# Layer 1 of a four-layer kernel: three state steps moved into the scan loop, chunks taken from the middle outwards

### What does this kernel compute?

```python
xs = jnp.stack([xf, xf[..., ::-1], xt, xt[..., ::-1]], axis=1)
dbc = jnp.einsum('bkcl,krc->bkrl', xs, x_proj_w)
dlt, b, c = (dbc[:, :, :R], dbc[:, :, R:R + N], dbc[:, :, R + N:])
...
dA = dlt[..., None] * A_log[None, :, :, None, :]
phi = jnp.exp(-jnp.cumsum(dA, axis=3))
dbx = dlt[..., None] * jnp.swapaxes(b, 2, 3)[:, :, None] * xs[..., None]
h = phi * jnp.cumsum(dbx / (phi + 1e-12), axis=3)
y = jnp.einsum('bkdln,bknl->bkdl', h, c) + Ds[None, :, :, None]
...
ys = (y1 + y2 + y3 + y4).reshape(Bs, E, Hs, Ws)
```

### What does the change do?

The state recursion is split: steps 0 to 3 stay ahead of the branch, steps 4 to 6 go into the first loop, one at each of its first three turns. The first loop takes the chunks in the order 3, 4, 2, 5, 1, 6, 0, 7, because the states of the middle chunks exist first. Each state matmul raises the semaphore by itself, so ScalarE and VectorE wait for their own one. The turned rows go out by pairs of chunks that are not neighbours after the first two pairs. C is rounded at turn 6 instead of 8 and its low part made at turn 8 instead of 10. The wait for the stacks moves behind the branch, ahead of the first `gram`, and the preparation of constants on VectorE moves behind all mask products. The other branch, which this run doesn't take, is adapted and left out here.

```diff
--- before.py
+++ after.py
@@ -400,6 +400,12 @@
 
         gates = (pc[:, :], px[0:EB, :])
 
+        def turned_pair(buf, n):
+
+
+            a, b = INWARD[n:n + 2]
+            return buf[:, a:b + 1:b - a, :]
+
         def kv_bank(c):
             p, o = (pb, pc)[c // 4], c // 2 % 2 * HL + c % 2 * 2 * C
             return p[:, o:o + 2 * C]
@@ -415,6 +421,8 @@
 
         pool_sum, sel_psum = rows(24, 1, C), (pb, pc, pa)
 
+        INWARD = [3, 4, 2, 5, 1, 6, 0, 7]
+        BEFORE = 4
         LAST = [(1, 0), (2, 0), (2, 1), (1, 1)]
         PIECES = [(slice(0, 256), slice(0, 256)), (slice(256, HL), slice(HL, HL + 256)), (slice(HL, L), slice(HL, L))]
         C1 = [(m, p, h) for h in range(2) for m, p in ((0, pa), (1, pc), (2, pb))]
@@ -499,9 +507,12 @@
 
             def turned_rows():
 
-                for c, n in ((0, 4), (4, 2), (6, 2)):
-                    sp.wait_ge(ev["w_o"], (c + n) // 2)
-                    sp.dma_start(turn_dram.rearrange("a h c e -> (a h) c e")[:, c:c + n, :], y_wh[:, c:c + n, :]).then_inc(ev["out_rows"], 16)
+                to = turn_dram.rearrange("a h c e -> (a h) c e")
+                sp.wait_ge(ev["w_o"], 2)
+                sp.dma_start(to[:, 2:6, :], y_wh[:, 2:6, :]).then_inc(ev["out_rows"], 16)
+                for n in (4, 6):
+                    sp.wait_ge(ev["w_o"], n // 2 + 1)
+                    sp.dma_start(turned_pair(to, n), turned_pair(y_wh, n)).then_inc(ev["out_rows"], 16)
                 sp.wait_ge(ev["out_rows"], 16 * (4 + 3))
                 for a in range(4):
                     by_row = turn_dram[a].rearrange("(n h) c e -> (h c) n e", n=NCH)
@@ -726,22 +737,22 @@
                 pe.wait_ge(ev["d_ex"], TURNS)
                 mm(pb[0:1, 0:TURNS], KC["k_tri"][:, 127:128], dsum, start=True, stop=True).then_inc(ev["ds_sum"], 1)
 
+                keep_warm(3, pa[:, HL:L])
+                pe.wait_ge(ev["d_v"], TURNS)
+                for k in range(BEFORE):
+                    next_states(k)
+
+            def next_states(k):
+
                 hp = pb[:, HL:HL + E]
-                for k in range(NCH - 1):
-                    for odd in range(2):
-                        c = NCH - 1 - k if odd else k
+                for odd in range(2):
+                    c = NCH - 1 - k if odd else k
+                    for turn in range(2):
                         if k:
-                            pe.wait_ge(ev["h_hs"], 2 * k - 1 + odd)
-                            pe.wait_ge(ev["h_hv"], 2 * k - 1 + odd)
-                        else:
-                            keep_warm(3 - 3 * odd, pa[:, HL:L])
-
-                            pe.wait_ge(ev["d_v"], TURNS)
-                        for turn in range(2):
-                            d, i = 2 * turn + odd, turn * NCH + c
-                            last = mm(hp[Q * d:Q * d + Q, :], XB[:, i, E + Q * odd:E + Q * odd + Q], VT[:, i, odd, :],
-                                      start=(k == 0), stop=True, skip_group_check=True)
-                        last.then_inc(ev["h_mm"], 1)
+                            pe.wait_ge(ev[("h_hs", "h_hv")[turn]], 2 * k - 1 + odd)
+                        d, i = 2 * turn + odd, turn * NCH + c
+                        mm(hp[Q * d:Q * d + Q, :], XB[:, i, E + Q * odd:E + Q * odd + Q], VT[:, i, odd, :],
+                           start=(k == 0), stop=True, skip_group_check=True).then_inc(ev["h_mm"], 1)
 
             def gate_products():
 
@@ -751,20 +762,21 @@
                             .then_inc(ev["z_mm"], 1)
 
             def flat_scan():
-                def gram(c):
-
-                    if c >= 2:
-
-                        pe.wait_ge(ev["w_gm"], c - 1)
+                def gram(n):
+
+                    c = INWARD[n]
+                    if n >= 2:
+
+                        pe.wait_ge(ev["w_gm"], n - 1)
                     for b in range(2):
-                        o = c % 2 * HL + b * 2 * CH
+                        o = n % 2 * HL + b * 2 * CH
                         last = mm(pc[:, o:o + 2 * CH], chunk(B_stack[b], c), C_stack[:, b, :, c * CH:(c + 1) * CH], start=True, stop=True)
                     last.then_inc(ev["w_g"], 1)
 
-                def chunk_rows(t, c, y):
+                def chunk_rows(t, n, c, y):
 
                     g = GM[c]
-                    mm(y, g[:, 0, t, :], VT[:, t * NCH + c, 0, :], start=(c % 2 == 0), stop=False, skip_group_check=True)
+                    mm(y, g[:, 0, t, :], VT[:, t * NCH + c, 0, :], start=(n % 2 == 0), stop=False, skip_group_check=True)
                     mm(y, chunk(T_c, c), HS[t][:, c, :], start=False, stop=False, skip_group_check=True)
                     mm(y, g[:, 1, t, :], VT[:, t * NCH + c, 1, :], start=False, stop=t == 1, skip_group_check=True).then_inc(ev["w_r"], 1)
 
@@ -774,24 +786,27 @@
                     if c % 2:
                         last.then_inc(ev["y_tr"], 1)
 
+                pe.wait_ge(ev["bc_in"], 256)
                 gram(0)
-
-                pe.wait_ge(ev["h_hs"], 2 * (NCH - 1))
-                pe.wait_ge(ev["h_hv"], 2 * (NCH - 1))
-                pe.wait_ge(ev["flag"], 1)
+                gram(1)
+
+                for n, c in enumerate(INWARD):
+                    if 0 < n < NCH - 1:
+                        gram(n + 1)
+                    if BEFORE + n < NCH - 1:
+                        next_states(BEFORE + n)
+                    if n % 2 == 0:
+
+                        pe.wait_ge(ev["h_hs"], 2 * BEFORE + n)
+                        pe.wait_ge(ev["h_hv"], 2 * BEFORE + n)
+                        if n >= 4:
+                            pe.wait_ge(ev["w_o"], n // 2 - 1)
+                    o = n // 2 % 2 * HL + n % 2 * E
+                    pe.wait_ge(ev["w_gm"], n + 1)
+                    chunk_rows(1, n, c, px[:, o:o + E])
 
                 for c in range(NCH):
-                    if c + 1 < NCH:
-                        gram(c + 1)
-                    if c >= 4:
-                        if c % 2 == 0:
-                            pe.wait_ge(ev["w_o"], c // 2 - 1)
-                    o = c // 2 % 2 * HL + c % 2 * E
-                    pe.wait_ge(ev["w_gm"], c + 1)
-                    chunk_rows(1, c, px[:, o:o + E])
-
-                for c in range(NCH):
-                    chunk_rows(0, c, y_row(c))
+                    chunk_rows(0, c, c, y_row(c))
                 pe.wait_ge(ev["w_o"], NCH // 2)
                 gate_products()
                 pe.wait_ge(ev["y_in"], 64)
...
@@ -966,7 +982,6 @@
                 layer1_in()
 
                 pe.wait_ge(ev["flag"], 2)
-                pe.wait_ge(ev["bc_in"], 256)
                 flat = pe.value_load(flag_i[0:1, 0:1], min_val=0, max_val=1)
                 with pe.If(flat):
                     flat_scan()
@@ -1093,11 +1108,11 @@
                     act.wait_ge(ev["proj"], h + 3)
                     fn(T_c[0:64, cs], pb[0:64, cs], ACT.Identity, bias=KC["k_mark"][0:64, 1:2]).then_inc(ev["bc_nat"], 1)
                 for i in range(TURNS):
-                    if i in (0, 8):
-
-                        act.wait_ge(ev["bc_nat"], i // 4 + 2)
-                        act.wait_ge(ev["bc_wh"], i // 4 + 4)
-                        fn((B_split, C_split)[i // 8][0].bitcast(F32R), (T_b, T_c)[i // 8], ACT.Copy).then_inc(ev["bc_hi"], 1)
+                    if i in (0, 6):
+
+                        act.wait_ge(ev["bc_nat"], i // 3 + 2)
+                        act.wait_ge(ev["bc_wh"], i // 3 + 4)
+                        fn((B_split, C_split)[i // 6][0].bitcast(F32R), (T_b, T_c)[i // 6], ACT.Copy).then_inc(ev["bc_hi"], 1)
                     if i % 2 == 0:
 
                         act.wait_ge(ev["d_tr"], i + 1)
@@ -1110,12 +1125,15 @@
                        accum_out=dsum[:, i:i + 1]).then_inc(ev["d_ex"], 1)
 
 
-                hp = pb[:, HL:HL + E]
-                for k in range(NCH - 1):
-                    for odd in range(2):
-                        act.wait_ge(ev["h_mm"], 2 * k + odd + 1)
-                        d = Q * odd
-                        fn(HS[0][d:d + N, NCH - 2 - k if odd else k + 1, :], hp[d:d + N, :], ACT.Copy).then_inc(ev["h_hs"], 1)
+                for k in range(BEFORE):
+                    keep_states(k)
+
+            def keep_states(k):
+
+                for odd in range(2):
+                    act.wait_ge(ev["h_mm"], 4 * k + 2 * odd + 1)
+                    d = Q * odd
+                    fn(HS[0][d:d + N, NCH - 2 - k if odd else k + 1, :], pb[d:d + N, HL:HL + E], ACT.Copy).then_inc(ev["h_hs"], 1)
 
             def gate_copies():
 
@@ -1126,17 +1144,19 @@
 
             def flat_scan():
 
-                for c in range(1, NCH, 2):
-                    act.wait_ge(ev["w_r"], c + 1)
-                    o = c // 2 % 2 * HL
-                    fn(y_wh[:, c - 1:c + 1, :], px[:, o:o + 2 * E].rearrange("p (c e) -> p c e", c=2), ACT.Copy).then_inc(ev["w_o"], 1)
+                for k in range(BEFORE, NCH - 1):
+                    keep_states(k)
+                for n in range(0, NCH, 2):
```

(38 more changed lines are left out.)

### What does the profiler show before the change?

How to read it: one execution, slowest core, us unless ns; L and a number is a source line. 1 busy time by engine, 2 the same in 40 slices (tenths; PEclk the granted TensorE clock), 3 DMA queues, 4 the chain that set the end, 5 groups by cost and what they waited for, 6 DMA issues and landing times.

```text
span 257.0 us, 2654 instructions; the slowest of 8 cores (255.1 to 257.0 us)
## 1 busy us (share of the span) xinstructions
PE 236.3 (92%) x894; PEld 122.7 (48%) x894; DVE 181.5 (71%) x385; ACT 83.8 (33%) x184; POOL 45.7 (18%) x35
## 2 busy tenths in 40 slices
PE   5899999999999989999998799979999999788782
PEld 1354444444443434445653699546444376327430
DVE  2979766979666376999786681098999376888554
ACT  3253000000003007876865210355471712262021
POOL 5036048393000070700000000010073000000000
PEclk9999999999999999999999999999999999999868
DMA  6975999997493000003656023300000000000001
GB/s 140 292 195 152 231 303 276 369 292 255 169 277 93 0 0 1 0 0 161 151 205 141 3 93 91 66 6 0 4 0 0 0 0 0 3 0 0 1 0 31
DMA packets 8050, 25.70 MB, mean 100 GB/s; under 512 B 1280, under 2 KB 2912, under 8 KB 7648
## 3 DMA queue, kind: packets, MB, share of 16 engines
q1 hardware_dynamic: 7808, 25.24, 33.8%
q10 hardware_dynamic: 224, 0.25, 0.3%
HBM read 20.83 MB, written 3.87 MB: 96 GB/s over the span
## 4 chain that ended last, share of the span: by engine, by line
PE 79%; DVE 12%; ACT 4%; issue 2%; DMA 2%; DVEq 0%; ACTq 0%
PE px L610 25%; PE px L658 9%; PE pc L556 4%; PE px L721 3%; PE pa L872 2%; PE pb L742 2%; PE pc L716 2%; DMA x<-x_dram 2%; PE pb L556 1%; PE pa L556 1%; PE px L767 1%; DVE stats L1343 1%; PE pa L590 1%; PE pc L937 1%; DVE arena L1461 1%
## 5 line engine op out<-in xcount | busy, mean ns | idle before, releaser
L610 PE MATMUL px<-ring,wsym 128*96 128x512 f32 x144 | 64.4, 592 | 0.0
L610 PEld LDWEIGHTS px<-ring,wsym 128*96 128x96 f32 x144 | 23.4, 163 | 32.1 <-issue 27.7
L1419 DVE TENSOR_TENSOR ring<-rep,ring 128x1024 f32<-128x1024 f32 x12 | 18.7, 1560 | 8.4 <-DMA ring<-pool_dram 8.4
L1058 ACT ACTIVATE arena<-pack 128x128 f32<-128x128 f32 x6 | 1.9, 389 | 56.3 <-DMA bkv<-b_kv_dram 56.3
L1439 DVE SCALAR_TENSOR_TENSOR pa<-arena,pack,pa 128x480 f32<-128x480 f32 (+2 forms) x21 | 18.5, 883 | 0.7
L556 PE MATMUL pc<-idle 128*128 128x512 bf16 x46 | 15.9, 495 | 1.3 <-POOL idle L1833 1.3
L658 PE MATMUL px<-arena,ring 128*128 128x512 f32 x32 | 13.9, 592 | 0.0
L1842 POOL TENSOR_TENSOR arena<-arena 128x480 f32<-128x480 f32 (+2 forms) x6 | 8.0, 1342 | 30.9 <-DMA arena<-pairs_dram 17.8
L721 PE MATMUL px<-pack,arena 128*128 128x384 f32 x32 | 13.2, 493 | 0.0
L1419 DVE TENSOR_TENSOR ring<-rep,pc 128x1024 f32<-128x1024 f32 x9 | 10.8, 1212 | 2.4 <-PE px L610 2.0
L1869 POOL MEMSET arena<- 128x204 f32 x2 | 0.7, 326 | 60.9 <-PE pb L773 60.9
(11 more groups left out here) (318 smaller groups left out, 466.0 us busy)
## 6 DMA issues: line engine op xcount, KB each, us to landing
ring<-pool_dram SPq DMA_DIRECT2D x12, 512.0 KB, 8.5
arena<-pairs_dram SPq DMA_DIRECT2D x3, 960.0 KB, 10.4
arena<-pairs_dram SPq DMA_DIRECT2D x2, 1152.0 KB, 14.7
pack<-pack_dram SPq DMA_DIRECT2D x4, 538.0 KB, 7.8
split_dram<-arena SPq DMA_DIRECT2D x3, 512.0 KB, 2.9
arena<-pairs_dram SPq DMA_DIRECT2D x1, 1344.0 KB, 13.7
pack<-pack_dram SPq DMA_DIRECT2D x2, 538.5 KB, 7.8
B_stacks<-split_dram SPq DMA_DIRECT2D x8, 128.0 KB, 3.4
```

The source lines that it names most:

```text
L610: return mm(px[0:C, h * HL:(h + 1) * HL], wsym[0:n, t * C:(t + 1) * C], slot(t, n)[:, h * HL:(h + 1) * HL], start=(t == 0), stop=(t == NPA ...
L1419: v.tensor_tensor(slot(n), row(rep, block), second, mul).then_inc(ev["pair_pp"], 1)
```

### How fast was the old version?

| what | number |
|---|---|
| median of 3 runs | 259.52 us (lowest 259.15) |
| the profiled execution | 258.85 us, span of its slowest core 257.0 us |
| TensorE busy | 236.3 us, 92% of the span |
| VectorE busy | 181.5 us, 71% |
| ScalarE busy | 83.8 us, 33% |
| GpSimd busy | 45.7 us, 18% |
| DMA traffic | 25.70 MB, mean 100 GB/s |
| granted TensorE clock of the cores | 0.982 to 0.991 of full speed |
| chain that ended last, by engine | TensorE 79%, VectorE 12%, ScalarE 4% |

### Faster or slower?

Change in run time: +0.39%.

| | kernel before | changed kernel |
|---|---|---|
| median of 20 runs | 258.70 us | 260.03 us |
| ratio, 95% interval | | 1.0039 [1.0024, 1.0054] |
| profiled execution | 258.85 us | 260.17 us |
| spans of the eight cores in it | 255.1 to 257.0 us | 254.1 to 258.4 us |

The forecast was 257.3 us, with 256.3 to 258.9 as its range. The ratio is taken over the fast runs alone (one run of each kernel was a slow one, 293.5 and 282.6 us) and is not the quotient of the two medians. In neither was the forecast 0.9% there. In the profiled executions the spans are spread wider than before: the fastest core won 1.0 us, the slowest lost 1.4, and the slowest sets the time.

The account below looks back on a forecast made before the run. Copy waits were taken to bound the state steps, TensorE's matmuls the loop apart from its first mask product. Savings of 3.2 and 0.2 us, less 0.9, net 2.5; less 0.3 for stalls, 2.2: forecast 257.3 us, range 256.3 to 258.9.

Parts of the forecast that it names:

- taking three state steps from ahead of the branch saves 3.2 us: Layer 1, ahead of the branch: three steps of 1.06 us leave the waiting phase, 3.2 us less, branch at about 139.5 us.
- the split semaphore 0.2: State steps left ahead of the branch: ScalarE copies without a pair's second matmul, some 0.08 us per round trip, 0.2 us.
- the loop takes 0.9 us more: Turned-scan loop: three steps of 0.47 us return, 1.4 us, the first hidden behind the first mask product, leaving 0.9 us.
- 0.3 for small stalls: Deduction from the net gain of 2.5 us for small stalls: 0.3 us, leaving 2.2 us.
- just in time: First loop: C, needed at about 139.9 us instead of 143.4, would be there at about 138.3 to 139.2 us.
- its rounding two turns earlier moves the loads by some 1.9 us: C's loads: last one issued at 137.6 us, landing 2.6 to 3.5 us later; earlier rounding moves that by some 1.9 us.
- The rival that the prediction named: Loop's first turns: copies, state matmuls and mask products in sequence, three turns from 1.7 to 2.8 us, 260.0 us; no chance stated.
- everything downstream only shifted: Behind the change: rows handed through memory go in one-chunk pieces, everything downstream shifts together and had room; nothing counted.

### Why was the prediction wrong?

The main cause: with three state steps moved behind the branch, TensorE reaches the first product of C and B before C's stacks have landed. It waits 0.7 to 2.5 us, and on some cores the granted clock falls to 0.50 in the wait or up to 1.8 us behind it and stays there for 3.4 to 6.8 us. The slowest of the eight cores sets the time, and in both profiled runs of the change that is a core which both waited and fell. With C's stacks filled early, from B's rows that lay in memory already (false values, the same bytes), so that this wait was gone, the kernel took 257.48 us, ratio 0.9945 [0.9924, 0.9967], and no core fell there; with the wait lengthened to 2.1 to 4.5 us it took 261.59 us, ratio 1.0114 [1.0079, 1.0149], and six cores fell; the change itself stands between, at 1.0039 in one comparison and 1.0002 in the other.

Point by point:

- **That taking three state steps from ahead of the branch saves 3.2 us, and the split semaphore 0.2, was right.** With C early, the first product starts 4.5 us after the first state step, before 8.0: 3.5 us. Letting each matmul raise the semaphore by itself gave more than the 0.08 us a step that was counted: steps start 0.92 us apart instead of 1.06.
- **That the loop takes 0.9 us more, and 0.3 for small stalls, was too low: 1.75 us** (first product to adding of the turned rows 22.2 us before, 23.95 with C early on a core at full clock). The first step did hide behind the first mask product. Against the 1.21 us of a turn before, the second and third turns grew by 0.63 and 0.66 us and not by 0.47, and in the fourth, where TensorE waited for a mask that VectorE makes behind its copies, by 0.45. With all seven steps ahead of the branch again the stretch took 22.2 us, so the new order costs nothing. So the stage's gain without any wait is 1.8 us and not 2.2.
- **That C would be there "just in time", as its rounding two turns earlier moves the loads by some 1.9 us, was the step that failed.** Measured against the first state step, the first load of C's stacks was issued 2.2 us ahead of it before the change and 2.4 us ahead after, mean of the eight cores: 0.2 us won of the 1.9. The last load landed 5.3 us after the first state step, before 5.7, while TensorE could use it from 4.5 on. The low part's store was issued two turns earlier, but it then ran beside the loads of B's stacks and behind the high part's store, and the queue waited for it 4.0 to 5.1 us; with the rounding put back to turn 8 that wait is 2.3 to 2.7 us, and C's loads start no later. The Trainium skill, "DMA: Bandwidth & Descriptors", section "Queues, rings and completion order", says that on each DMA engine the descriptors are consumed in ring order; the traces agree, as the store issued while B's loads and the other store were under way was waited for about twice as long as the one issued when B's loads had all but landed. The prediction moved an issue and took its landing time along unchanged.
- **What a late C costs was not counted at all.** The prediction gave the arrival as 138.3 to 139.2 us against a need at 139.9, for one core, and had no term for the miss. On the slowest core of the profiled run the first product came 1.8 us later than on the core that waited least, and half clock cost it 2.6 us more (26.6 us for what takes 24.0 at full clock). Its sum: 3.5 us won ahead of the branch, 1.8 lost to the loop, 1.8 to the wait, 2.6 to the clock: 2.7 us longer than before, while the core that waited least took 1.7 us less. The slowest span grew by only 1.4 us, since this core began its first state step at 134.2 us and the slowest one before at 135.4.
- **That half clock comes from the idle time** is seen by setting the cores of the profiled runs side by side. Among the 32 that waited for C's stacks (the change twice, the rounding put back, the stores held back), half clock followed on none of the 11 that waited less than 1.3 us, on 3 of the 12 with 1.3 to 2.0 us, and on 7 of the 9 with more. Among the 32 that did not wait for them (the kernel before, C early, all state steps ahead of the branch, ten matmuls on an idle bank in place of the wait) none was below 1.00 from 134 to 150 us. The Trainium skill, "TensorE: Matmul & The Clock Gate", "Part 1: The HAM clock gate", says that a hardware block sets the share of clock pulses by how busy TensorE has recently been; the trace agrees, with 1.00 before 2.5 us of idle time and 0.50 behind it.
- **The rival that the prediction named, copies and mask products one after the other at 2.8 us a turn, didn't come about.** The loop's first turns took 1.84 and 1.87 us at full clock. That its time of 260.0 us is nearly the measured 260.03 is a coincidence; three turns longer by 1.1 us on top of 257.3 would have made 260.6.
- **The forecast also started too high.** It took 2.2 us off 259.52 us, a median of three runs; the comparison had 258.70 for the kernel before. From there the same 2.2 us give 256.5, so the miss is 3.5 us and not the 2.7 that the two times show.
- **That everything downstream only shifts was true of the work and not of the clock.** The turned rows, sent in pieces, were never waited for. But in layer 2, at 222 to 230 us, cores fell to half clock in every version of the changed kernel: four of eight with C early, two of eight in each of the six other profiled runs, and none in that of the kernel before. Where this lasted 3.4 us, the time behind the adding of the turned rows stayed at 90.5 to 91.4 us; where it lasted 6.8 us (five cores of three versions) it was 92.5 to 92.7. With C early the slowest core of the profiled run is one of these, which fits that 1.7 us on the mean core became 1.4 us of time.

Left open: why one core falls after a wait of 1.4 us and another stays after 1.7, why the changed versions show the drop in layer 2 (arriving earlier is not it: a core of the kernel with the stores held back began the adding of the turned rows at 167.6 us, 1.8 us later than any core before the change, and fell too), and where the difference between 1.0039 and 1.0002 comes from. Whether the early rounding costs anything by itself can't be told either (0.9993 without it, 1.0002 with it); that it brings nothing is shown.

### What carries over to other kernels?

When work is moved out of the way of the critical engine, the next thing to ask is which transfer was hidden behind that work, and whether it has landed at the new, earlier point; an earlier issue is not an earlier landing while other transfers are in flight. A wait of one to two microseconds costs more than itself where it lets TensorE's clock fall, and with eight cores it is enough that one of them falls: look at the spans and clocks of all cores, not only at the mean. The margin counted on here was 0.7 to 1.6 us, worked out for one core; over the eight cores of one run C's last landing came 4.5 to 6.3 us after the first state step.

### What did the runs show of the hardware that was not expected?

- A store of 512 KB was waited for 2.3 to 2.7 us when the eight loads issued ahead of it had all but landed and one other store was under way, and 4.0 to 5.1 us when it was issued 2 us earlier, with the loads and that store under way; with both stores held back until the loads had landed it was 3.1 to 3.5 us, and the kernel was 1.1% slower.
- The same program shows half clock on different cores from run to run: cores 4, 6 and 7 in one profiled run of the changed kernel, core 0 in the other. Waits of 1.4 to 2.5 us were followed by it on some cores and not on others; waits of 0.7 to 1.2 us never were. On five of the ten cores where it followed, it began 1.2 to 1.8 us after the wait had ended.
- Two versions with the same arithmetic in layer 2 differ there in the clock: 0.50 from 226 to 230 us on two cores after all state steps ahead of the branch, 1.00 on the same cores in the kernel before.
